# Gram matmuls of an attentional factorization machine: 128 partitions with half-zero weights, or 64 partitions with one scaled copy

**Profiler page.** One profiled execution on the slowest core, in us unless ns is written; L12 is line 12 of the kernel. 1 busy time (PEld: TensorE's weight loads), 2 busy tenths in 40 slices (PEclk: granted clock), 3 DMA queues, 4 the chain that ended last, 5 costly groups with the idle time before them and its releaser, 6 DMA issues.

```text
span 843.7 us, 30455 instructions
## 1 busy us (share of the span) xinstructions
PE 784.2 (93%) x12600; PEld 336.8 (40%) x12600; DVE 701.3 (83%) x1181; ACT 647.6 (77%) x679; POOL 548.8 (65%) x530
## 2 busy tenths in 40 slices
PE   0378699999999999999999999999999999999998
PEld 0133244444434444444344444444444444344443
DVE  3367788889998888899888888998888899888883
ACT  2257577888788788888878888887878788887885
POOL 4377776666677666666776666667766666767500
PEclk9979899999999999999999999999999999999999
DMA  7458887532323335332222336232222545222100
GB/s 237 109 26 26 26 25 25 22 22 22 21 23 23 21 21 22 21 22 22 22 23 22 21 21 22 21 24 21 23 22 21 22 21 22 24 20 23 9 1 2
DMA packets 19137, 24.20 MB, mean 29 GB/s; under 512 B 9704, under 2 KB 9773, under 8 KB 19117
## 3 DMA queue, kind: packets, MB, share of 16 engines
q0 software_dynamic: 16640, 17.07, 37.2%
q1 hardware_dynamic: 1703, 3.61, 1.2%
q10 hardware_dynamic: 774, 3.25, 1.0%
HBM read 20.59 MB, written 3.31 MB: 28 GB/s over the span
## 4 chain that ended last, share of the span: by engine, by line
PE 86%; POOL 4%; issue 3%; DMA 2%; SPq 2%; DVE 2%; ACT 0%; DVEq 0%; POOLq 0%
PE Z L549 51%; PE SG L564 27%; POOL rows L276 4%; PE SG L579 4%; PE Z L513 4%; DVE X L409 1%; DMA table<-joined 1%; DMA rows<-table,joint_idx 1%; SPq L236 1%; PE Z L634 0%; SPq L237 0%; SPq L229 0%; SPq L239 0%; SPq L238 0%; PE Z L622 0%
## 5 line engine op out<-in xcount | busy, mean ns | idle before, releaser
L276 POOL DMA_INDIRECT rows<-table,joint_idx x504 | 530.8, 1053 | 233.0 <-issue 143.9
L409 DVE TENSOR_TENSOR X<-V 128x992 f32<-128x992 f32 (+15 forms) x1024 | 635.8, 692 | 39.8 <-PE Z L549 21.5
L489 ACT ACTIVATE H<-Z,bias 128x1024 f32<-128x1024 f32 x512 | 536.5, 1119 | 111.2 <-PE Z L549 107.8
L549 PE MATMUL Z<-X,w_sb 64*64 64x512 f32 x4096 | 472.8, 598 | 9.2 <-DVE X L409 4.7
L549 PEld LDWEIGHTS Z<-X,w_sb 64*64 64x64 f32 x4096 | 153.0, 133 | 241.6 <-issue 236.7
L564 PE MATMUL SG<-H,score_w 128*32 128x496 f32 (+15 forms) x4096 | 248.4, 382 | 0.0
L564 PEld LDWEIGHTS SG<-H,score_w 128*32 128x32 f32 x4096 | 109.4, 110 | 204.0 <-issue 109.5
L435 ACT ACTIVATE pV<-V,pmask 128x1024 f32<-128x1024 f32 x64 | 80.8, 1266 | 0.1
L378 DVE TENSOR_TENSOR prod<-SG,gram 128x496 f32<-128x496 f32 x32 | 21.6, 674 | 67.2 <-PE SG L564 67.2
L424 ACT COPY V<-Z 128x1024 f32<-128x1024 f32 x31 | 31.4, 1013 | 44.2 <-PE Z L513 44.1
L579 PE MATMUL SG<-V,pV 128*32 128x32 f32 x4096 | 43.6, 198 | 1.9 <-ACT pV L435 1.6
(11 more groups left out here) (42 smaller groups left out, 31.9 us busy)
## 6 DMA issues: line engine op xcount, KB each, us to landing
rows<-table,joint_idx POOLq DMA_INDIRECT x504, 3.6
table<-joined ACTq DMA_DIRECT2D x2, 792.0 KB
table<-joined SPq DMA_DIRECT2D x2, 792.0 KB
raw<-in_L_rec_emb_v_dram ACTq DMA_DIRECT2D x2, 768.0 KB, 6.7
raw<-in_L_rec_emb_v_dram SPq DMA_DIRECT2D x2, 768.0 KB, 9.1
idx_raw<-in_r_x_dram SPq DMA_DIRECT2D x4, 64.0 KB, 5.9
rows<-in_L_rec_emb_v_dram,idx POOLq DMA_INDIRECT x8, 6.4
w_all<-in_L_rec_w_dram,idx POOLq DMA_INDIRECT x8
```

Source lines behind the costliest of these rows:

```text
L276: pool.indirect_dma_start(out=rows[t % 2][:, g * FILL_M + m, half, c0:c1], out_offset=None, in_=source, in_offset=bass.IndirectOffsetOnAxi ...
L409: last_one = nc.vector.tensor_tensor(xo, vj, vi.unsqueeze(3).to_broadcast(shape), ALU.mult)
L489: nc.scalar.activation(H[:, s % H_SLOTS, :, COLS * g:COLS * g + COLS], Z[:, z_slot(r), :, :], ACT.Relu, bias=bias[:, 0:1]).then_inc(hid_re ...
L549: done = nc.tensor.matmul(Z[64 * par:64 * par + 64, z_slot(r), half, :], w_sb[k, :], X[k, s % X_SLOTS, par, COLS * g:COLS * g + COLS], sta ...
```

**Old kernel.**

- time, median of 3 runs: 853.59 us (851.52 to 857.8)
- profiled execution: time, span: 845.8 us, 843.7 us
- busy: PE (matmul): 784.2 us, 93%
- busy: PEld (weight load): 336.8 us, 40%
- busy: DVE (VectorE): 701.3 us, 83%
- busy: ACT (ScalarE): 647.6 us, 77%
- busy: POOL (GpSimd): 548.8 us, 65%
- granted TensorE clock, mean: 0.988 of full speed

**Computes.**

```python
V = emb_v[x]                                # 32 x 2048 x 64
VV = V[iu] * V[ju]                          # 496 pairs
hid = relu(einsum('pbk,kh->pbh', VV, at_w) + at_b)
score = einsum('pbh,ho->pbo', hid, at_h)
pooled = sum(VV * score, axis=0)            # 2048 x 64
prob = sigmoid(pooled @ p + w0 + sum(w1[x], axis=0))
```

**Modification.** The masked columns `pmask` go, with the VectorE instructions that make them. `pV` is held once, scaled by `pcol`, and ScalarE writes it in two calls over half of the samples each (512 elements a partition) and no longer in two calls over all of them (1024). The matmul of a gram takes 64 partitions of `pV` and `V`. An empty instruction stands between the waits and the first gram.

```diff
-        pV = sb("pV", [128, 2 * GROUP, 2, 2, FIELDS // 2])
+        pV = sb("pV", [128, 2 * GROUP, 2, FIELDS // 2])
...
-            def keep_pv(t, parity, half):
+            def keep_pv(t, parity, g):
...
-                    act.wait_ge(pmask_ready, 1)
+                    act.wait_ge(small_loaded, 16 * 9)
...
-                nc.scalar.activation(pV[:, :, half, :, :], V[parity][:, :, :].rearrange("p b (i c) -> p b c i", c=2),
-                                     ACT.Copy, scale=pmask[:, half:half + 1]).then_inc(pv_ready, 1)
+                b0, b1 = g * GROUP, (g + 1) * GROUP
+                nc.scalar.activation(pV[:, b0:b1, :, :], V[parity][:, b0:b1, :].rearrange("p b (i c) -> p b c i", c=2),
+                                     ACT.Copy, scale=pcol[:, 0:1]).then_inc(pv_ready, 1)
...
+                pe.nop(nofuse=True)
                 for b in range(GROUP):
                     for g in range(2):
                         for half in range(2):
-                            at = 32 * (2 * g + half)
+                            at, k = 32 * (2 * g + half), slice(64 * half, 64 * half + 64)
                             last = nc.tensor.matmul(SG[parity][at:at + 32, b, :],
-                                                    pV[:, g * GROUP + b, half, :, :].rearrange("p c i -> p (c i)"),
-                                                    V[parity][:, g * GROUP + b, :], start=(b == 0), stop=(b == GROUP - 1),
+                                                    pV[k, g * GROUP + b, :, :].rearrange("p c i -> p (c i)"),
+                                                    V[parity][k, g * GROUP + b, :], start=(b == 0), stop=(b == GROUP - 1),
                                                     skip_group_check=True)
```

More of the change, by code:

```diff
@@ L112, in afm_kernel @@
         pcol = sb("pcol", [128, 1])
-        pmask = sb("pmask", [128, 2])
         w0_sb = sb("w0_sb", [QUARTERS, 1])
@@ L169, in afm_kernel @@
         consts_ready = sem("consts_ready")
-        pmask_ready = sem("pmask_ready")
         score_w_cleared = sem("score_w_cleared")
@@ L350, in _ @@
             nc.vector.tensor_scalar(pick_Q[:, :], jrow_i[:, 0:QUARTERS], row_q[:, :], None, ALU.is_equal).then_inc(mask_chain, 1)
-            nc.vector.memset(pmask[:, :], 0.0).then_inc(mask_chain, 1)
             dve.wait_ge(small_loaded, 16 * 9)
@@ L359, in _ @@
             last.then_inc(consts_ready, 1)
[L360 to L364, removed]
             def mask_gram(t, parity):
@@ L479, in relus @@
                         first_keep_v(1)
-                        for half in range(2):
-                            keep_pv(0, 0, half)
+                        for g in range(2):
+                            keep_pv(0, 0, g)
                         keep_w1(0, 0)
@@ L492, in relus @@
                     keep_v(1, 1)
-                    for half in range(2):
-                        keep_pv(1, 1, half)
+                    for g in range(2):
+                        keep_pv(1, 1, g)
                     keep_w1(1, 1)
```

**Estimate beforehand.** The prediction took TensorE to bound the kernel, with 86% of the chain that ended last. It summed 853.6 + 5.4 (change of shape) - 1.2 (first fill's shorter wait) to about 857 us, range 842 to 872.

**After the run.** The kernel needs nearly the same time, 0.36% more.

The changed kernel takes 855.8 us (median of 42 runs, 849.06 to 860.63), the kernel before 852.12 us (42 runs, 846.91 to 857.8). The ratio is 1.0036, 95% interval 1.0019 to 1.0053: slower by a third of a per cent, 3.1 us by the ratio (1.6 to 4.5 by its interval) and 3.7 by the medians. The profiled execution took 851.68 us, with a span of 849.6 us.

The account below looks back on a forecast made before the run.

Parts of the forecast that it names:

- a shorter wait: First fill's wait of 1.6 us, for ScalarE's copies, shrinks by some 1.2 us, taken off the sum.
- The grams would keep their pace: Grams on TensorE, 10.6 ns each, stay at that pace: columns, number of matmuls and four column groups are unchanged.
- The cost of the shape change: Scores to grams, 128 by 32 to 64 by 32: 0.17 us in each of 32 fills, 5.4 us added.
- The copies of ScalarE lie off the path: ScalarE loses half of its 80.8 us of copies, off the path; only the first fill's wait shrinks.
- Slower, if the halves take turns at one PSUM bank: Row halves of grams go one after the other: 1.39 us becomes up to 2.7, time about 898; chance about 0.2.
- Faster, if one half's loads run under the other half's matmuls: Grams fall to 7.2 ns, 14 us less: about 847, or 842 without shape cost; faster by over 1% given 0.24.

**Why the prediction was right.**

The prediction said 857 us, no change beyond 1% as the likeliest outcome, with a small loss from one more change of TensorE's array shape in each fill. The kernel went from 852.12 to 855.8 us, ratio 1.0036 (1.0019 to 1.0053), and that is the reason. That a loss of 4.2 us was forecast and one of 3.1 to 3.7 measured is in part luck: the sum held 5.4 us for the change of shape, of which 2.9 came, and took off 1.2 us for a shorter wait, which the traces do not show as a gain.

**The main cause.** The blocks of scores, right ahead of the grams, run on TensorE's array as 128 by 32; grams over 128 partitions did too, and grams over 64 partitions run as 64 by 32. With equal shapes the grams' first weights were loaded 0.14 us ahead of the first gram, under the scores' last matmuls; with unequal shapes the weight path idled for 0.28 us and the first gram came 0.11 us later (1.86 us behind the start of the scores instead of 1.75). Less some 0.02 us that the grams' stretch gave back, a fill grew by 0.095 us, and the 30 fills whose grams follow scores without another wait by 2.9 us, on an engine that is 93% busy. With the matmuls over 64 partitions put alone into the kernel before, both half-zero copies kept, the 1.87 us and the loss were there (855.97 us against 851.39). With the one copy and the empty instruction kept and the matmuls put back to 128 partitions, 1.75 us returned and the time was 852.67 us; its ratio of 1.0015 (0.9984 to 1.0046) does not by itself exclude the loss, the trace does. With the second half of each burst put back to 128 partitions, a further change of shape inside the grams, matmuls and weight loads stopped just there, 0.12 us from the last start over 64 partitions to the first over 128; a burst took at least 1.45 us instead of 1.29, and the kernel 862.25 us. With four empty instructions in place of one, over 64 partitions, 1.86 us stayed, and that kernel took 857.27 us. The Trainium skill, "TensorEngine Tiling (Array Packing)", Key Properties, says that changing the tiling mode, not just the tile, drains TensorE. The traces agree, at 0.11 us behind the scores and 0.15 us amid the grams; whether the array empties, or the loads are only held back, they do not show.

**The grams would keep their pace: right.** The prediction argued that their columns, their number and the four column groups stay. A burst of 64 matmuls, 128 records, took 1.31 us (10.2 ns a record) over 128 partitions and 1.29 (10.1 ns) over 64. (The 4,096 that the prediction calls matmuls are records, two for each of 2,048.) Half the partitions bought 0.02 us.

**The cost of the shape change: mis-sized.** It was priced at 0.17 us for each of 32 fills, 5.4 us in all: a weight load laid bare, 0.109 us, and 0.06 us in which the stretch of the grams was not busy. Only the first part came, 0.11 us; that it equals the length of a load is not shown to be more than a likeness, since load and first gram start together in the trace. The 0.06 us belong to the way out, from grams to the 64 by 64 hidden layer; that change of shape was there before, and it was no dearer from 64 by 32 (1.33 - 1.29 = 0.04 us from the grams' end to the hidden layer, 0.04 to 0.07 before). Counting it again was the main error; the 0.02 us that the grams gave back and the first two bursts, which do not follow scores without another wait, make up the rest, and 5.4 us should have been 2.9.

**The copies of ScalarE lie off the path: right.** They fell from 80.8 to 49.4 us, and the relus' wait for TensorE rose from 107.8 to 144.9. The 1.2 us foreseen from the first fill's wait for `pV` were at most the 0.8 by which that wait shrank (1.6 to 0.8 us), and the profiled executions show no gain of it: the burst behind that wait then stopped for 1.55 us, and the first gram came 1.2 us later, with the first rows.

**Slower, if the halves take turns at one PSUM bank: did not come.** That would have made the grams of a fill up to 2.7 us and the time about 898 (902 with the sum's own 5.4 and -1.2). Grams of both row halves wrote one bank at 10.1 ns a record, and a fill's took 1.29 us. The prediction went by the Trainium skill, "TensorEngine Tiling (Array Packing)", Gotcha 1, which says that different row tiles cannot access one bank at once; no sign of that shows here, where they write different groups of 32 partitions. The Trainium skill, "PSUM — Partial Sum Buffer", in its section on bank collisions, quotes that wide sentence too, and reports as measured the collision of two row tiles in one bank and one quadrant of 32 partitions. The run agrees with that narrower form, and does not test it, as these grams never share a quadrant.

**Faster, if one half's loads run under the other half's matmuls: did not come.** That would have brought the grams to 7.2 ns, 14 us less; by the sum's own terms that is 843 us, or 838 without the shape change, and not the 847 and 842 that were stated. They stayed at 10.1 ns, so giving neighbouring grams different partitions did not quicken the pair of load and matmul.

**What to carry to other kernels.**

Where small matmuls stand between blocks of another array shape, compare shapes before partitions: here a small matmul over half the partitions ran at the same 10 ns a record, and one more change of shape cost 0.11 to 0.15 us each time. Half-zero operands that keep the neighbour's shape were the cheaper choice, because the copies that they cost lay on an engine that waits for TensorE. Price a change of shape at the place where it is new, and leave out the one that both kernels have.

**What the runs showed of the hardware that was not expected.**

Three more empty instructions ahead of the grams left scores to grams at 1.86 us: behind a block of 1.9 us of matmuls they added nothing. A change of shape amid the grams cost 0.15 us at least, but about half of those bursts lasted 1.53 to 1.69 us, and three bursts of the changed kernel 1.52 or 1.53 instead of 1.29. Most of these hold a single stop of 0.08 to 0.21 us near the end of the burst; no engine that the trace shows ended it.
